# One decoder layer on one core: zero products ahead of the first stage, a batch order without breaks in cross-attention, an earlier expert gather, and stage ends without a drain

### Which function is being tuned?

```python
    # cross-attention
    q_hk = (hidden_q @ Wq.T).reshape(b, s, H, K)
    q_big = jnp.einsum('bshk,hkq->bshq', q_hk, w_kc_q)
    ...
    q_r = jnp.einsum('bshq,hqr->bhsr', q_big, W_qr)
    k_r = jnp.einsum('bld,hdr->bhlr', kv_rope, W_kr)
    scores = jnp.einsum('bhsr,bhlr->bhsl', q_r, k_r)
    attn = jax.nn.softmax(scores, axis=-1)
    ctx_c = jnp.einsum('bhsl,bld->bhsd', attn, kv_rope)
    ctx_lat = jnp.einsum('bhsd,hkd->bshk', ctx_c, w_kc_kv)
    out = ctx_lat.reshape(b, s, H * K) @ Wo.T
    ...
    # experts
    for e in range(E):
        h = jax.nn.silu(x @ w0[e]) * (x @ w1[e])
        out = out + cw[:, e:e + 1] * (h @ wo[e])
```

### What does the change do?

1. prepare: DVE sets two tiles to zero, and PE multiplies them 11 times (128x512 each) before it waits for the first load, and 8 times more ahead of the first m2 product. Their bank is taken from the ring, which has 7 banks in place of 8. The second group's W_kc_q is loaded ahead of x, the last group ahead of the rotary tables and the first keys. In the list of steps the second half of the layer norm and some transposes of x stand elsewhere.
2. cross_attention: the lag of two batches runs on over the end of a group, so the last two batches of a group are finished among the next group's first scores; the next group's query products stand together between the groups.
3. moe: the constants of the routing (gate, before, numbers) are loaded during self_attention, and their tiles are allocated ahead of it. POOL issues the gather of the first tile's output rows and of the second tile's rows ahead of its two weight splits.
4. All five stages end with a block made with no_gpsimd_drain=True.

```diff
@@ prepare
-        NB = 8
+        idle_w, idle_x = (ctx.enter_context(nc.sbuf_tensor(f"p_idle_{n}", [P, w], F32R)) for n, w in (("w", P), ("x", BANK)))
+        NB = 7
+        idle_bank = ctx.enter_context(nc.psum_tensor("p_idle_bank", [P, BANK], F32))
...
-        steps += [("spread", 1)] + merged(1) + keyless(2) + [("root", 1)] + turns(2, 3) + [("scale", 1), ("m2", 2)] + turns(4, 5)
-        steps += keyless(3) + merged(2) + [("m2", 3)] + turns(6, 7) + [("krT", 0), ("krT", 1), ("lastT",)] + merged(3)
+        steps += merged(1) + keyless(2) + [("spread", 1)] + turns(2, 3) + [("m2", 2), ("root", 1), ("scale", 1)]
+        steps += keyless(3) + turns(4, 5) + merged(2) + [("m2", 3)] + turns(6, 7) + [("krT", 0), ("krT", 1), ("lastT",)] + merged(3)
...
-        with nc.Block() as block:
+        with nc.Block(no_gpsimd_drain=True) as block:
...
                 load_group(0)
+                sp.dma_start(kcq[:, 1], kcq_d[1]).then_inc(kcq_in[1], 16)
                 sp.dma_start(x[:, 0:NT // 2], x_d[:, 0:NT // 2]).then_inc(x_in[0], 16)
-                load_group(1)
+                load_rest(1)
+                load_group(2)
                 sp.dma_start(x[:, NT // 2:], x_d[:, NT // 2:]).then_inc(x_in[1], 16)
-                load_group(2)
...
                 sp.dma_start(wkr, A["W_kr"].rearrange("h c r -> c h r")).then_inc(wkr_in, 16)
+                load_group(3)
                 sh.load_tables(sp)
                 sh.load_keys(sp, 0, 0)
-                load_group(3)
                 sh.load_keys(sp, 0, 1)
...
+                nc.vector.memset(idle_w[:, :].bitcast(F32), 0.0).then_inc(idle_set, 1)
+                nc.vector.memset(idle_x[:, :].bitcast(F32), 0.0).then_inc(idle_set, 1)
...
+                def keep_busy(count):
+                    for _ in range(count):
+                        nc.tensor.matmul(idle_bank[:, :], idle_w[:, :], idle_x[:, :], start=True, stop=True)
+
+                pe.wait_ge(idle_set, 2)
+                keep_busy(11)
                 pe.wait_ge(ident_in, 16)
                 for s in steps:
                     if s not in job:
                         continue
+                    if s == ("m2", 0):
+                        keep_busy(8)
@@ cross_attention
             for b in range(GB):
-                if b >= LAG:
-                    steps += probs(i, b - LAG)
+                n = GB * i + b
+                if n >= LAG:
+                    steps += probs(*divmod(n - LAG, GB))
                 steps += [("sc", i, b)]
                 if more and b < SLOTS:
                     steps += [("qr", i + 1, b)]
-                if b >= LAG:
-                    steps += [("av", i, b - LAG)]
+                if n >= LAG:
+                    steps += [("av", *divmod(n - LAG, GB))]
...
-            a, z = GB - LAG, GB - 1
             if more:
-                steps += probs(i, a) + queries(i + 1, 0) + [("qr", i + 1, PAIRS - 2), ("av", i, a)] + queries(i + 1, 1)
-                steps += [("qr", i + 1, PAIRS - 1)] + probs(i, z) + queries(i + 1, 2) + [("av", i, z)] + queries(i + 1, 3)
-            else:
-                steps += probs(i, a) + [("av", i, a)] + probs(i, z) + [("av", i, z)]
+                steps += queries(i + 1, 0) + [("qr", i + 1, PAIRS - 2)] + queries(i + 1, 1) + [("qr", i + 1, PAIRS - 1)]
+                steps += queries(i + 1, 2) + queries(i + 1, 3)
+        for b in range(GB - LAG, GB):
+            steps += probs(SG - 1, b) + [("av", SG - 1, b)]
@@ self_attention, sync engine
+                sp.dma_start(sh.gate[:, :, :], A["gate_w"].rearrange("(c p) e -> p c e", p=P)).then_inc(sh.const_in, 16)
+                sp.dma_start(sh.before[:, :], A["before"]).then_inc(sh.const_in, 16)
+                sp.dma_start(sh.numbers[:, :], A["numbers"]).then_inc(sh.const_in, 16)
@@ moe, sync engine and gpsimd
-                sp.dma_start(gate[:, :, :], A["gate_w"].rearrange("(c p) e -> p c e", p=P)).then_inc(const_in, 16)
-                sp.dma_start(before[:, :], A["before"]).then_inc(const_in, 16)
-                sp.dma_start(numbers[:, :], A["numbers"]).then_inc(const_in, 16)
...
                 gather_rows(0, slice(0, 1))
+                pool.wait_ge(x_out, 16)
+                gather_base(0, slice(0, 1))
+                pool.wait_ge(xT_ready, 1)
+                gather_rows(1, slice(1, 2))
                 for p in BY_POOL:
                     lo(0, p)
-                pool.wait_ge(xT_ready, 1)
-                gather_rows(1, slice(1, 2))
-                pool.wait_ge(x_out, 16)
-                gather_base(0, slice(0, 1))
                 over_tiles(pool, tile)
```

More of the change, by code:

```diff
@@ L165, in prepare @@
         ready, hi_done, free, kcqT_done = sem("ready"), sem("hi"), sem("free"), sem("kcqT_done")
-        xn_done, dve_chain, last_done = (sem(n) for n in ("xn_done", "dve_chain", "last_done"))
+        xn_done, dve_chain, last_done, idle_set = (sem(n) for n in ("xn_done", "dve_chain", "last_done", "idle_set"))
         def keyless(g):
@@ L196, in load_group, with load_rest @@
                     sp.dma_start(kcq[:, g], kcq_d[g]).then_inc(kcq_in[g], 16)
+                    load_rest(g)
+                def load_rest(g):
                     sp.dma_start(wqr[:, g * HG:(g + 1) * HG].rearrange("q h c r -> q h (c r)"), wqr_d[g]).then_inc(wqr_in[g], 16)
@@ L442, in queries @@
             return [("qp", i, jj, e) for jj in quads for e in range(2)]
-        def late_ranks(i):
-            return queries(i, 0) + [("qr", i, PAIRS - 2), ("qr", i, PAIRS - 1)] + queries(i, 1)
         def keys(i, k):
@@ L1163, in moe @@
         xnT = sb("xnT", [P, 2, DCH, P])
-        gate = sb("gate", [P, DCH, E])
-        before, ones = sb("before", [P, P]), sb("ones", [P, P])
-        numbers = sb("numbers", [P, NUMBERS])
+        gate, before, numbers, ones = sh.gate, sh.before, sh.numbers, sb("ones", [P, P])
         cut = np.cumsum([0, E, E, P, COLS, KT, MAXTILE + 8, TILES])
@@ L1192, in moe @@
         lg, rk, total, row_bank = hT_bank, [xT_bank, up[0]], up[1], y_bank
-        const_in, ones_done = sem("const_in"), sem("ones_done")
+        const_in, ones_done = sh.const_in, sem("ones_done")
         raw_in, hi_done, lo_done = ([sem(f"{n}{p}") for p in range(PIECES)] for n in ("raw_in", "hi_done", "lo_done"))
@@ L1654, in decoder_layer @@
         sh.self_norm, sh.route_norm = LayerNorm(nc, ctx, "s_ln"), LayerNorm(nc, ctx, "r_ln")
+        sh.gate, sh.before, sh.numbers = (sb(ctx, n, shape) for n, shape in (("gate", [P, DCH, E]), ("before", [P, P]), ("numbers", [P, NUMBERS])))
+        sh.const_in = ctx.enter_context(nc.semaphore("const_in"))
         project_context(nc, A, sh)
```

### What does the profiler show before the change?

The page is one execution under the profiler, slowest core; times in us unless marked ns, Lnnn a source line. Parts: engine busy times, 40 slices in busy tenths (PEclk is TensorE's granted clock), DMA queues, the critical chain, the costliest instruction groups (busy, mean ns, idle before and its releaser), DMA issues. The chain is left out here.

```text
span 1135.0 us, 15725 instructions
## 1 busy us (share of the span) xinstructions
PE 1025.6 (90%) x5747; PEld 859.0 (76%) x5748; DVE 602.9 (53%) x1022; ACT 387.8 (34%) x734; POOL 335.0 (30%) x256
## 2 busy tenths in 40 slices
PE   7999999986699969999999987667999999999995
PEld 7988888875468857878787876656888888888884
DVE  2647787885543334473736466441266545557361
ACT  2346666664232121120202111331255425344240
POOL 0238685842010000000000000342254552556261
PEclk9999999999799988999999999568999999999999
DMA  9413433323742131101011001932156653666200
GB/s 331 127 38 84 108 92 107 99 69 105 280 162 87 37 121 47 39 27 37 22 47 38 1 1 31 390 120 107 40 180 209 204 193 117 207 224 233 84 23 15
DMA packets 76148, 127.23 MB, mean 112 GB/s; under 512 B 12375, under 2 KB 25399, under 8 KB 75072
## 3 DMA queue, kind: packets, MB, share of 16 engines
q1 hardware_dynamic: 70176, 111.84, 29.7%
q0 software_dynamic: 4880, 12.59, 3.4%
q10 hardware_dynamic: 1040, 2.10, 0.5%
HBM read 112.03 MB, written 17.89 MB: 114 GB/s over the span
## 5 line engine op out<-in xcount | busy, mean ns | idle before, releaser
L64 PE MATMUL f_up<-f_w_hi,f_xT_lo 128*128 128x512 f32 x320 | 129.5, 405 | 1.4 <-DVE f_xT_lo L59 1.4
L66 PE MATMUL f_up<-f_w_hi,f_xT_hi 128*128 128x512 f32 x320 | 125.8, 393 | 0.0
L65 PE MATMUL f_up<-f_w_lo,f_xT_hi 128*128 128x512 f32 x320 | 125.6, 392 | 0.0
L1231 POOL TENSOR_TENSOR f_w_lo<-f_raw,f_w_hi 128x2048 fp32r<-128x2048 f32 x19 | 101.5, 5368 | 56.4 <-ACT f_w_hi L1329 56.4
L1329 ACT CAST f_w_hi<-f_raw 128x2048 fp32r<-128x2048 f32 x48 | 91.8, 1916 | 35.4 <-PE f_up L66 18.4
L1231 DVE TENSOR_TENSOR f_w_lo<-f_raw,f_w_hi 128x1024 fp32r<-128x1024 f32 (+1 forms) x57 | 99.8, 1781 | 3.1 <-issue 1.9
L954 POOL COPY s_v<-s_v_all 128x1024 f32<-128x1024 f32 x4 | 4.2, 1042 | 322.1 <-PE s_ring L66 322.1
L597 ACT ACTIVATE x_attn<-x_score,x_negmax 128x257 f32<-128x257 f32 x128 | 59.0, 475 | 49.5 <-DVE x_negmax L625 49.4
L59 DVE TENSOR_TENSOR f_hT_lo<-f_hT,f_hT_hi 128x512 fp32r<-128x512 f32 x40 | 27.6, 691 | 90.1 <-ACT f_hT_hi L1343 90.1
L1343 ACT CAST f_hT_hi<-f_hT 128x512 fp32r<-128x512 f32 x40 | 23.5, 587 | 140.5 <-PE f_hT L1577 140.5
L64 PEld LDWEIGHTS f_up<-f_w_hi,f_xT_lo 128*128 128x128 f32 x320 | 60.8, 190 | 13.2 <-DVE f_xT_lo L59 1.8
(11 more groups left out here) (281 smaller groups left out, 2533.2 us busy)
## 6 DMA issues: line engine op xcount, KB each, us to landing
f_raw<-in_w SPq DMA_DIRECT2D x32, 1024.0 KB, 5.0
f_raw<-in_ffn_wo SPq DMA_DIRECT2D x16, 1024.0 KB, 7.6
x_end_all<-last_key_weights SPq DMA_DIRECT2D x32, 256.0 KB, 3.4
o_raw<-ctx_out SPq DMA_DIRECT2D x8, 1024.0 KB, 4.8
ctx_out<-ctx_tile SPq DMA_DIRECT2D x22, 256.0 KB, 3.9
p_wq<-in_Wq SPq DMA_DIRECT2D x4, 1024.0 KB, 10.1
x_raw<-in_ctx SPq DMA_DIRECT2D x32, 128.0 KB, 3.2
o_wo<-in_Wo SPq DMA_DIRECT2D x4, 1024.0 KB, 10.0
```

Source lines behind the costliest of these rows:

```text
L64: nc.tensor.matmul(out, lhs_lo, rhs_hi, start=first, stop=False)
L65: nc.tensor.matmul(out, lhs_hi, rhs_lo, start=False, stop=False)
L66: return nc.tensor.matmul(out, lhs_hi, rhs_hi, start=False, stop=last)
L1231: return engine.tensor_tensor(w_lo[:, p, at], raw[:, p, at], w_hi[:, p, at].bitcast(F32), ALU.subtract)
```

### How fast was the old version?

| what | value |
|---|---|
| time, median of 3 runs | 1131.13 us (1125.72 to 1134.39) |
| the profiled execution's own time, its span | 1136.73 us, 1135.0 us |
| PE, PEld busy | 1025.6 us (90%), 859.0 us (76%) |
| DVE, ACT, POOL busy | 602.9, 387.8, 335.0 us |
| PE busy in the stretch 0 to 28 us, DMA there | 20.78 us, 332 GB/s |
| PE busy in the stretch 85 to 114 us (cross-attention) | 27.55 of 29 us |
| PE busy in the stretch 720 to 800 us (routing, first tiles) | 52.96 of 80 us |
| PE busy in the stretch 800 to 1100 us (experts) | 299.45 of 300 us |

### Did it help?

The edit saved 1.6% of the run time.

The changed kernel takes 1112.51 us (median; 1109.34 to 1115.81) against 1132.76 us before: ratio 0.9835, 95% interval 0.9803 to 0.9867. The forecast was 1107 us.

What follows compares the result with a forecast made beforehand. The prediction took TensorE to set the end in nearly every stage, through idle time and half-speed stretches. Terms of 11, 2, 9 and 0.5 us sum to 22.5 us, rounded up a little for the median: 1107 us, range 1096 to 1120.

Steps and rivals of the forecast that it cites:

- largest term: First stage: zero products warm a cold TensorE during the first load, shrinking about 35 us to about 19; taken as 11 us.
- cross-attention: Breaks between groups cost 3.1 us behind the last query ranks, plus similar waits; less new ScalarE and VectorE waits, 2 us.
- the stage ends: Stage change near 60 us leaves 1.67 us idle, mostly last copies; the drain and the constants give 0.5 us.
- The gather: First expert tiles: second gather issued ahead of two GpSimd splits removes TensorE's 7.45 us idle and following slow clock; 9 us.
- one execution's 35 us at the slow rate: First stage: TensorE starts at 6.45 us, is fast only by 41.5 us, about 35 us slow, nearly without idle time.
- a small deduction: First stage: waits for loads, some 11.6 MB needing about 35 us, stand against the warm-up gain, within the 11 us.
- one wait: Cross-attention: the three breaks between groups cost 3.1 us behind the last query ranks.
- The forecast's other part: Expert tiles: the slow clock after the 7.45 us gap also goes, giving 9 us together, passed on by the busy loop.
- Drain and constants: Stage ends and routing: the drain and the constants together give 0.5 us.
- The strongest counter-case: Zeros fail or loads cool TensorE, zeros cost 3 us, queries stall 4 us at three breaks: about 1137 us; slower 0.03.

Runs made afterwards that it cites:

- run 12: Not a run's label: "in one run 12 transposes fell to the slow rate" counts 12 transposes in an unnamed run, 2.77 us.

### Why the forecast time held and its largest term did not

The forecast of 1107 us (range 1096 to 1120) held the measured 1112.51 us, in part by luck. Its largest term, the first stage, was far too large, and two terms that were too small, cross-attention and the stage ends, made up for most of that. The gather was about right.

**Main cause of the 20 us.** Three parts carry most of it, each seen in the trace and undone by itself on the chip:
- the early gather, the largest: the stretch between the transposes of the first two expert tiles took 12.35 to 13.70 us in seven profiles with the new order on GpSimd and 19.67 to 19.96 us in four with the old one. With the old order alone put back the kernel takes 1121.66 us (0.9928 of before, against 0.9835 with the whole change, a loss of about 10 us with intervals of nearly 4 us on each);
- the end without GpSimd's drain: the tail behind VectorE's last instruction was 8.9 us in four profiles with the drain and 3.8 us in seven without it; with the drain back at the last stage alone the kernel takes 1117.33 us (0.9869);
- cross-attention's list: 223.21 to 225.14 us in five profiles with the old list, 218.97 to 221.40 us in six with the new one, 3.6 us on the mean; with the old list alone put back the kernel takes 1115.5 us (0.9867).

For the drain and the list the whole time moved within its interval (0.9803 to 0.9867 with the whole change, 0.9816 to 0.9921 and 0.9819 to 0.9915 without the one and the other), so there the stretches of the profiles show the gain, and not the totals.

The first stage adds something too: its end moved from 60.84, 55.59 and 57.97 us in three profiles with the old order of loads and steps and no zeros to 56.52, 55.01, 52.13 and 53.59 us in four with the new order and the zeros, a difference of the means of 3.8 us, with much scatter. The old order with the zeros ended it at 52.15 us in the one profile taken, so no run shows that the new order by itself helps this stage.

**First stage, forecast 11 us, 4.3 us in the compared profiles.** Two steps failed. The first was to take one execution's 35 us at the slow rate as a property of the kernel. Two further profiles of the same stage, from the kernel before with an edit in its last stage alone, got fast near 17 and 19 us, after the same products at the same times. The Trainium skill's page "TensorE: Matmul & The Clock Gate" (Part 1) says that how many slow products a kernel shows varies from run to run, since what watches the activity does not start with the kernel. These profiles agree that it varies: the rise came at 41, 19 and 17 us. But the page speaks of 6, 11 or 14 slow products, and here 48 went ahead of the earliest of these rises and some 150 ahead of the latest; why that one came so late is open.

That leaves the zeros little to give. Without them the changed kernel takes 1111.03 us (0.9821 against 0.9835), and added to the kernel before, with their ring of 7 banks, they made it slower (1.0035, interval 1.0012 to 1.0058). The load takes most of what is left: with the zeros TensorE reaches the last group's transposes early and stands there until 32.4 us; without them it reaches them at 33.8 us. The forecast counted the loads in its sum, but as a small deduction, where they are a floor.

The second failed step was to put no price on what the new order of loads brings to run side by side. The rotary products of GpSimd used to run from 33.9 to 41.1 us and now run from 39.8 to 47.1 us, on top of VectorE's rotation of the last key. Four products of 0.21 to 0.28 us took 0.97 to 2.45 us, TensorE waited 2.88 us and ran its last 32 products in 7.06 us in place of 3.79. With GpSimd held until the key is rotated the same stage ends at 49.98 us, and without the zeros at 49.13 us; in the five profiles with the collision it ends at 52.13 to 56.52 us. From 60.84 to 49.98 us is 10.9 us, so in the compared profiles this collision is what kept the stage from the 11 us forecast. Held and without zeros the kernel takes 1105.42 us, against 1111.03 us without zeros and with the collision; the ranges of their runs do not meet, though the intervals of their ratios overlap a little (0.9728 to 0.9814 and 0.9801 to 0.9842). With the zeros in place the same hold moved the whole time only from 0.9835 to 0.9831, within its interval; why is open.

The Trainium skill's page "SBUF — State Buffer" ("SBUF: two separate sides") says that VectorE and GpSimd share a pair of ports, that a VectorE operation with two SBUF inputs contends for it with a GpSimd operation that reads SBUF, and that the loser is blocked for the other's whole instruction. The trace agrees: the VectorE products have two SBUF inputs, and the last of them, issued 0.04 us behind a GpSimd product of 2.34 us, lasted 2.45 us.

**Cross-attention, forecast 2 us, 5.3 us in the compared profiles, 3.6 us on the mean of all.** The mechanism was right and the size was taken from one wait. That wait, behind the last query ranks, hardly moved (3.1 to 2.6 us). TensorE's idle time in the whole stage fell from 24.2 us (225.14 less 200.90 busy) to 20.0 us (219.87 less 199.89), and with the old list it is 23.7 us: many small waits, not the one listed first.

**Gather, forecast 9 us, 6.9 us in the compared profiles, 8.4 us on the mean of all.** The mechanism was right, and so was the size: 6.8 us between the two tiles and 1.6 us behind them. The wait of 7.45 us is gone. The forecast's other part, the slow rate behind that wait, shows in the stretch from the second tile's transposes to VectorE's end: 349.0 to 350.5 us in seven profiles with the early gather, 350.3 to 352.0 us in four without. What is missing in the compared profiles lies in the first tile, where the changed kernel became fast later: 14 of its products took over 0.55 us, against 7 in the kernel before. The products at the rise, before and then after:

```profile
760.30 0.63 PE L64 MATMUL f_up<-f_w_hi,f_xT_lo 128*128 128x512 f32 x1
760.73 0.50 PE L65 MATMUL f_up<-f_w_lo,f_xT_hi 128*128 128x512 f32 x1
```

```profile
752.86 0.63 PE L64 MATMUL f_up<-f_w_hi,f_xT_lo 128*128 128x512 f32 x1
753.28 0.56 PE L65 MATMUL f_up<-f_w_lo,f_xT_hi 128*128 128x512 f32 x1
```

The first tile's products start at 757.58 and 747.57 us, so this cost about 1.1 us. It does not belong to the change: over all eleven profiles 7, 8 or 14 products are slow there, with the old order of gathers and with the new one.

**Drain and constants, forecast 0.5 us.** The step that failed was to judge the drain by the stage ends inside the kernel. Two of them show no cost before or after (1.67 and 1.74 us of TensorE's idle time ahead of cross-attention, 0.42 and 0.48 us of VectorE's ahead of moe). At the end of the last stage it cost 5.1 us. That stage is the one in which GpSimd issues indirect transfers; whether the drain waits for those was not tried. The constants gave nothing: the layer norm ended at the same moment.

**The strongest counter-case** (about 1137 us: zeros that do not warm or waits that cool TensorE again, queries that stall) was half right: TensorE ran slowly again behind several waits for loads, and the zeros do not pay. But the zeros did warm it, and the queries did not stall.

### What carries over to other kernels?

Before an engine is warmed up or sped up, find what it would wait for next: here loads that land at 32.4 us took back most of what the warm-up had gained. A stretch at the slow rate in one execution is a sample (a rise at 41, 19 or 17 us in one stage, 7, 8 or 14 slow products in another); profile the kernel again before it is given a price. When a change moves a transfer, follow the engine that it releases, and look at what that engine then runs beside: GpSimd products that came 6 us later stretched VectorE products of 0.2 to 0.3 us to as much as 2.4 us.

### What did the runs show of the hardware?

- In the first 40 us the granted clock of the rows does not tell TensorE's rate. In the windows of the kernel before it stands at 1.00 (2.4 GHz) while 32 products take 6.93 us; in those of the changed kernel it shows 0.50 (1.2 GHz) where 32 take 7.06 us (columns: PE busy, PEld busy, VectorE, ScalarE, GpSimd, granted clock, DMA share, GB/s). At the start, go by the products' own durations.

```profile
32.00:36.00 4.00, 4.00 (x21) 4.00 (x21) 3.97 (x9) 0.69 (x2) 2.10 (x1) 1.00 0.92 292
```

```profile
48.00:52.00 4.00, 4.00 (x20) 4.00 (x20) 2.16 (x6) 0.58 (x1) 0.00 (x0) 0.50 0.00 0
```

- GpSimd's drain at the end of a kernel cost 5.1 us here, with the same time in every profile: tails of 8.9 us in four with it, and of 3.8 us in seven without it.
- The length of a wait does not tell whether TensorE is slow behind it. Ahead of 12 transposes a wait of 1.58 us was followed by 2.83 us for them, in place of 1.56, and one of 0.91 us, in another run, by 1.61 us. But ahead of the last 32 products of the first stage a wait of 0.71 us for the rotated key was followed by 5.23 us for them, one of 2.88 us by 7.06 us, and one of 1.95 us by 3.76 us, which is the fast rate. And in one run 12 transposes fell to the slow rate (2.77 us) with no wait ahead of them.
